# Six numbers in a DMA issue table: where a scan kernel loads its B rows and its next input, on one core

## The chip, the cores and the metric

The kernel runs on one core of one Trainium2 chip. The metric is the device time of one execution in microseconds; before the change three executions gave 3994.58, 3995.63 and 3997.25 us, median 3995.63. Everything is float32.

## What is computed

A Mamba-like layer and a gated feed-forward layer, each with a residual and a layer norm, on 16 sequences of 1024 tokens and 256 features. The part around the change is the selective scan:

```python
proj = xi @ W_x.T + b_x
delta = jax.nn.softplus(proj[..., :DI])          # DI = 512 channels
B_ssm = proj[..., DI:DI + N]                     # N = 16 states
C_ssm = proj[..., DI + N:]
dA = jnp.exp(delta[..., None] * -jnp.exp(A_log))
dBx = delta[..., None] * B_ssm[:, :, None, :] * xi[..., None]
def step(h, inp):
    da, dbx, c = inp
    h = da * h + dbx
    y = jnp.einsum('bdn,bn->bd', h, c)
    return (h, y)
...
y = (ys + xi * D) * silu(res)
x = layernorm(x + y @ W_out.T + b_out)
# then three "coupling" cycles of a small gelu net on x, and a second layernorm
```

## The kernel before, in words

The scan of one batch is cut into 64 units. A unit is one 128x1024 tile: 32 channels times 4 states on the partitions, all 1024 tokens in the free dimension. In the text units are numbered 0 to 63 within their batch, and "the boundary" is the place where unit 63 of a batch is followed by unit 0 of the next. For each unit t:

- ScalarE makes da = exp(delta_q * A) (L820);
- GpSimd makes dbx = u_q * b_quad (L1067), up to 7 units ahead, as the ring `work` has 7 slots; a slot is free once TensorE has reduced the unit 7 before;
- VectorE scans (L994);
- the product with C goes to VectorE (L1002) or, for the 26 units of a batch listed in `POOL_AT` (1, 4, 6, 8 to 12 and others, 58 to 61 among them), to GpSimd (L1074), which takes it 3 units later in its own order;
- TensorE sums the four states into y_sum (L731).

`b_quad` and `c_quad` hold four tiles each, j = 0 to 3: unit t reads tile j = t mod 4 of B and C. They stay for a whole batch and are reloaded from a scratch in DRAM at the boundary; tile j of B (called B0 to B3 here) can be loaded once dbx of unit 60 + j of the old batch is done, tile j of C (C0 to C3) once the product of unit 60 + j is done. Unit 0 of the new batch needs B0 and C0, unit 1 B1 and C1, and so on.

Beside the scan, the same loop position t carries the projections and convolution of the batch after, and the output projection (tasks "o"), the coupling cycles ("f") and the second norm ("e") of the batch before. Each engine walks its own list in the order of t; nothing moves at run time. The task tables give the position of each piece.

All DMAs of the loop are issued by one queue, SyncE (SP), in the order of t. A DMA whose wait is not satisfied holds all that stand behind it. At one t the order is that of the code: y and s_quad traffic, delta and u stores and loads, `yg` loads (L441), the x1 stores, the output, `x_res` (L515, the raw input x of the batch, 1 MB into the tile `big`), the gate stores (L405), the x_feat load, and last, for j = 0 to 3 in turn, B tile j and C tile j (L446). `LB_AT`, `LC_AT` and `XRES_AT` are the positions of those. x_res waits for `e_ready`, the end of the last "e" task of the batch before the last, since that task reads `big`; the next reader of x_res is the first "o" task, 5 positions into the next batch.

```python
def load_b(nb, j):
    sp.wait_ge(bc_stored, 64 * (nb + 1))
    if nb:
        sp.wait_ge(dbx_ready, PERIOD * nb - PHASE + j + 1)
    load_rows(j, b_quad, 0, b_in_)
```

Of the kernel before, what the change touches and what calls it, by code (L numbers as in the profile page):

```python
# [86 lines left out]
RESST_AT = (4, 28, 47, 61)  # L87
X1ST_AT = (15, 16)
RES_IN_AT = 28
XRES_AT = 66  # L90
OUT_AT = (64, 64)
XFEAT_AT = 48
BCST_AT = 54
LB_AT, LC_AT = (55, 55, 60, 60), (61, 62, 61, 63)
SILU_AT = (8, 32, 45, 55)


# [55 lines left out]
def batch_at(t, position):  # L153

    f, rest = divmod(t - position, PERIOD)
    return f if rest == 0 and 0 <= f < BATCH else None
# [60 lines left out]
def build(nc, x, xT, weights, vectors, out):  # L217
# [7 lines left out]
    with ExitStack() as ctx:  # L225
# [139 lines left out]
        def _(sp):  # L365
# [105 lines left out]
            for t in range(FIRST, END):  # L471
# [30 lines left out]
                for h in range(2):  # L502
                    if (f := batch_at(t - PERIOD, OUT_AT[h])) is not None:
                        sp.wait_ge(e_norm, 4 * f + 2 * h + 2)
                        for r in range(2):
                            sp.dma_start(out[f, h * L:(h + 1) * L, :].rearrange("(n r p) c -> r p n c", p=P, r=2)[r],
                                         oT[:, r, h * L:(h + 1) * L].rearrange("p (n c) -> p n c", n=2)) \
                              .then_inc(out_done[h], 16)
                if (f := batch_at(t, XRES_AT)) is not None:
                    if f == 0:  # L510
# [639 lines left out]
```

## Time and profile before

| | |
|---|---|
| median of 3 executions | 3995.63 us |
| the profiled execution's own time | 3995.63 us |
| its span, first to last instruction | 3993.8 us |
| mean granted TensorE clock | 0.943 |
| GpSimd (POOL) busy | 3652.9 us, 91% |
| TensorE (PE) busy | 3525.4 us, 88% |
| VectorE (DVE) busy | 3426.8 us, 86% |
| ScalarE (ACT) busy | 2959.9 us, 74% |
| DMA | 630.05 MB, 158 GB/s mean, 47.3% of 16 engines |

Four engines are close to full and hand each other tiles of 1 to 2.4 us, so the busy shares alone don't say which one sets the time: the waits and the chain of work do. The profiled execution lies at the median, and 1.8 us of its time lie around the span.

### The profile page before, as it was taken

How to read it: one execution, taken by the hardware profiler on the slowest of the kernel's cores; microseconds unless marked ns; L12 is line 12 of the kernel's file. 1: busy time of each engine (PE TensorE's matmuls, PEld its weight loads, DVE VectorE, ACT ScalarE, POOL GpSimd, SP SyncE). 2: the span in 40 equal slices, each digit the busy share in tenths (PEclk: the TensorE clock that was granted, in tenths of full speed). 3: DMA queues.
4: the chain of work that ended last, by engine and by line, in shares of the span. 5: the costliest groups of instructions: out<-in, count | busy, mean ns of one | idle time of the engine just before them, and what ended most of it. 6: DMA issues, size and time to landing. Idle time of an engine off the chain costs nothing.

```text
span 3993.8 us, 51746 instructions
## 1 busy us (share of the span) xinstructions
PE 3525.4 (88%) x18776; PEld 1616.0 (40%) x18776; DVE 3426.8 (86%) x2508; ACT 2959.9 (74%) x3918; POOL 3652.9 (91%) x1668
## 2 busy tenths in 40 slices
PE   7669989899999989989899999989999899997767
PEld 3224353443434334353443534334353444434234
DVE  4988988989898898988889898898989989898871
ACT  4547868778687877868778786877868778786753
POOL 4999999999999999999999999999999999999870
PEclk9779999999999999999999999999999999998888
DMA  5344464543636455373543636355373543546321
GB/s 184 132 162 146 152 208 142 186 136 135 211 124 207 146 176 162 129 226 124 186 147 138 196 124 219 134 183 161 123 232 122 191 158 135 178 148 198 120 93 37
DMA packets 329647, 630.05 MB, mean 158 GB/s; under 512 B 27953, under 2 KB 226609, under 8 KB 329137
## 3 DMA queue, kind: packets, MB, share of 16 engines
q1 hardware_dynamic: 329392, 626.74, 47.3%
q8 instruction: 150, 2.46, 0.3%
q14 instruction: 105, 0.85, 0.1%
HBM read 456.76 MB, written 169.87 MB: 157 GB/s over the span
## 4 chain that ended last, share of the span: by engine, by line
PE 38%; ACT 20%; POOL 14%; DVE 13%; issue 7%; DMA 6%; SPq 2%; DVEq 0%; ACTq 0%; POOLq 0%
POOL work L1067 8%; DVE da L994 7%; ACT L756 7%; ACT da L820 6%; PE banks L600 6%; PE banks L606 5%; POOL work L1074 4%; PE banks L591 4%; PE banks L637 4%; PE banks L613 4%; PE y_sum L731 3%; PE banks L685 3%; DMA c_quad<-bc_scratch 3%; DMA u_q<-u_scratch 3%; PE banks L691 3%
## 5 line engine op out<-in xcount | busy, mean ns | idle before, releaser
L1067 POOL TENSOR_TENSOR work<-u_q,b_quad 128x1024 f32<-128x1024 f32 x1024 | 2394.6, 2367 | 96.2 <-DMA u_q<-u_scratch 64.3
L820 ACT ACTIVATE da<-delta_q,neg_a 128x1024 f32<-128x1024 f32 x1024 | 1126.2, 1112 | 549.3 <-DVE work L1002 433.2
L994 DVE TENSOR_TENSOR_SCAN da<-da,work 128x1024 f32<-128x1024 f32 x608 | 1389.5, 2285 | 132.9 <-ACT da L820 123.4
L1074 POOL TENSOR_TENSOR work<-work,c_quad 128x1024 f32<-128x1024 f32 x416 | 983.3, 2364 | 9.0 <-DVE work L994 8.5
L994 DVE TENSOR_TENSOR_SCAN work<-da,work 128x1024 f32<-128x1024 f32 x416 | 946.1, 2278 | 34.3 <-ACT da L820 30.1
L731 PE MATMUL y_sum<-work,v_all 128*32 128x256 f32 x8192 | 608.9, 399 | 266.9 <-DVE work L1002 143.3
L1002 DVE TENSOR_TENSOR work<-da,c_quad 128x1024 f32<-128x1024 f32 x608 | 744.1, 1224 | 53.0 <-DMA c_quad<-bc_scratch 29.0
L756 ACT ACT_TABLE_LOAD x563 | 722.3, 1283 | 14.5 <-DMA v_all<-in_vectors 4.0
L731 PEld LDWEIGHTS y_sum<-work,v_all 128*32 128x32 f32 x8192 | 201.1, 110 | 725.9 <-issue 252.5
L613 PE MATMUL banks<-xi,w_all 128*128 128x512 f32 x1024 | 480.2, 613 | 9.4 <-ACT g_act L801 5.1
L600 PE MATMUL banks<-xi,taps 128*128 128x512 f32 x984 | 451.7, 605 | 0.0
L685 PE MATMUL banks<-oT,w_all 128*128 128x512 f32 x768 | 398.9, 648 | 7.7 <-POOL oT L1085 7.7
L591 PE MATMUL banks<-x_feat,w_all 128*128 128x512 f32 x512 | 271.5, 669 | 31.3 <-ACT big L791 22.1
L606 PE MATMUL banks<-x_feat,w_all 128*128 128x512 f32 x512 | 273.9, 675 | 26.4 <-DVE big L1017 25.7
L613 PEld LDWEIGHTS banks<-xi,w_all 128*128 128x128 f32 x1024 | 188.6, 193 | 260.0 <-issue 238.1
L600 PEld LDWEIGHTS banks<-xi,taps 128*128 128x128 f32 x984 | 178.9, 190 | 240.7 <-issue 240.3
L791 ACT ACTIVATE big<-banks,v_all 128x512 f32<-128x512 f32 x336 | 219.3, 685 | 69.3 <-PE banks L685 49.3
L1092 POOL TENSOR_TENSOR soft<-delta,xi 128x1024 f32<-128x1024 f32 x64 | 151.0, 2359 | 112.9 <-DVE delta L1027 112.9
L637 PE MATMUL banks<-w_all,yg 128*128 128x256 f32 x1024 | 244.1, 382 | 0.0
L685 PEld LDWEIGHTS banks<-oT,w_all 128*128 128x128 f32 x768 | 139.8, 202 | 191.7 <-issue 179.9
L637 PEld LDWEIGHTS banks<-w_all,yg 128*128 128x128 f32 x1024 | 196.4, 192 | 27.1
L722 PE MATMUL y_sum<-xi,diag_d 128*32 128x256 f32 x2048 | 167.7, 400 | 33.6 <-DVE s_quad L974 33.6
(86 smaller groups left out, 3175.8 us busy)
## 6 DMA issues: line engine op xcount, KB each, us to landing
delta_q<-delta_scratch SPq DMA_DIRECT2D x256, 512.0 KB, 5.6
u_q<-u_scratch SPq DMA_DIRECT2D x256, 512.0 KB, 6.0
delta_scratch<-delta SPq DMA_DIRECT2D x64, 512.0 KB, 2.7
u_scratch<-soft SPq DMA_DIRECT2D x64, 512.0 KB, 3.3
b_quad<-bc_scratch SPq DMA_DIRECT2D x64, 512.0 KB, 4.5
c_quad<-bc_scratch SPq DMA_DIRECT2D x64, 512.0 KB, 7.3
s_quad<-res_scratch SPq DMA_DIRECT2D x128, 256.0 KB, 3.9
y_scratch<-s_quad SPq DMA_DIRECT2D x128, 256.0 KB, 3.3
```

The source lines that it names most:

```text
L600: mm = pe.matmul(banks[:, bank, to:], taps[:, m, k, :], xi[:, nb % 2, m, half * L + to - s:half * L + L - s], start=k == 3, stop=k == 0)
L606: mm = pe.matmul(banks[:, bank, :], w_in[:, k, DI + m * P:DI + m * P + P], x_feat[:, k, half * L:half * L + L], start=k == 0, stop=k == 1)
L613: mm = pe.matmul(banks[:, bank, :], w_x[:, k, m * P:m * P + P], xi[:, nb % 2, k, half * L:half * L + L], start=k == 0, stop=k == 3)
L637: mm = pe.matmul(half, yg[:, n % 2, k, r * P:r * P + P], w_out[:, k, :], start=False, stop=k == 3)
L685: mm = pe.matmul(shared, w1[:, k, m * P:m * P + P], oT[:, k, half * L:half * L + L], start=k == 0, stop=k == 1)
L731: mm = pe.matmul(y_sum[GROUP * i:GROUP * i + GROUP, cols], fold, work[:, un % WORK, QT * i:QT * i + QT], start=False, stop=done)
L756: nc.scalar.preload_act_table_set(name)
L820: act.activation(da[:, t % 2, :], delta_q[:, slot, :], ACT.Exp, scale=neg_a[:, t % PERIOD:t % PERIOD + 1]).then_inc(da_ready, 1)
L994: dve.tensor_tensor_scan(dst, da[:, t % 2, :], work[:, slot, :], 0.0, ALU.mult, ALU.add) \
L1002: dve.tensor_tensor(work[:, slot, :], da[:, t % 2, :], c_quad[:, j, :], ALU.mult).then_inc(prod_dve, 1)
L1067: pool.tensor_tensor(work[:, slot, :], u_q[:, copied, :], b_quad[:, j, :], ALU.mult) \
L1074: pool.tensor_tensor(work[:, un % WORK, :], work[:, un % WORK, :], c_quad[:, un % PHASE, :], ALU.mult) \
```

## The change

```diff
-XRES_AT = 66
+XRES_AT = 62
-LB_AT, LC_AT = (55, 55, 60, 60), (61, 62, 61, 63)
+LB_AT, LC_AT = (59, 55, 57, 63), (61, 62, 61, 63)
```

Only the order of issues on SyncE changes; the lists of the other four engines are the same, instruction by instruction. The first batch's own B and C loads come from another table and stay. The change acts at the 15 boundaries between batches, and x_res also moves for the last batch.

SyncE ahead of a boundary, before (`bc_scratch` holds B and C in DRAM, `soft` is the u tile, `s_std` the gates):

```order
L446 DMA b_quad<-bc_scratch 128x1x1024 x2
L375 DMA delta_scratch<-delta 128x1024
L428 DMA y_scratch<-s_quad 128x2x256
L418 DMA s_quad<-res_scratch 128x2x256
L383 DMA u_scratch<-soft 128x1024
L391 DMA delta_q<-delta_scratch 128x1x1024
L400 DMA u_q<-u_scratch 128x1x1024
L446 DMA b_quad<-bc_scratch 128x1x1024 x2
L391 DMA delta_q<-delta_scratch 128x1x1024
L400 DMA u_q<-u_scratch 128x1x1024
L405 DMA res_scratch<-s_std 32x4x256 x4
```

The same place now:

```order
L446 DMA b_quad<-bc_scratch 128x1x1024
L375 DMA delta_scratch<-delta 128x1024
L428 DMA y_scratch<-s_quad 128x2x256
L418 DMA s_quad<-res_scratch 128x2x256
L383 DMA u_scratch<-soft 128x1024
L446 DMA b_quad<-bc_scratch 128x1x1024 x2
L391 DMA delta_q<-delta_scratch 128x1x1024
L400 DMA u_q<-u_scratch 128x1x1024
L391 DMA delta_q<-delta_scratch 128x1x1024
L400 DMA u_q<-u_scratch 128x1x1024
L405 DMA res_scratch<-s_std 32x4x256 x4
```

Before, the pairs were B0, B1 and then B2, B3. Now B1 stands alone, the pair behind the u store is B2, B0, and B3 has left this place.

SyncE right behind it, before (`in_x` is the raw input, so L515 is x_res):

```order
L446 DMA c_quad<-bc_scratch 128x1x1024 x4
L428 DMA y_scratch<-s_quad 128x2x256
L506 DMA out<-oT 128x2x256 x4
L418 DMA s_quad<-res_scratch 128x2x256
L400 DMA u_q<-u_scratch 128x1x1024
L391 DMA delta_q<-delta_scratch 128x1x1024
L441 DMA yg<-y_scratch 32x4x256 x4
L515 DMA big<-in_x 128x8x256
L391 DMA delta_q<-delta_scratch 128x1x1024
```

The same place now:

```order
L446 DMA c_quad<-bc_scratch 128x1x1024 x2
L515 DMA big<-in_x 128x8x256
L446 DMA c_quad<-bc_scratch 128x1x1024
L446 DMA b_quad<-bc_scratch 128x1x1024
L446 DMA c_quad<-bc_scratch 128x1x1024
L428 DMA y_scratch<-s_quad 128x2x256
L506 DMA out<-oT 128x2x256 x4
L418 DMA s_quad<-res_scratch 128x2x256
```

The C tiles go in the order C0, C2, C1, C3 in both. x_res now stands between C2 and C1, and B3 between C1 and C3. In the last batch, where no B and C follow, x_res moves from behind the first four `yg` loads to ahead of the last y store and the output of the batch before.

## Rows read from the trace of the kernel before

**Rows 1.** Waits of the whole run: us in total, times, longest us
```profile
DVE work L1002 <- DMA c_quad<-bc_scratch: 29.0, 16, 4.8
POOL work L1067 <- PE y_sum L731: 19.4, 15, 3.3
PE banks L632 <- DMA big<-in_x: 13.4, 2, 13.1
POOL work L1067 <- DMA b_quad<-bc_scratch: 12.0, 2, 10.5
```

**Rows 2.** Chain of work that ended last, at one boundary: start us, us, what
```profile
2194.56 2.32 POOL work L1067
...
2196.95 0.51 SPq L446
...
2201.88 6.19 DMA c_quad<-bc_scratch
...
2208.09 1.24 DVE work L1002
```

**Rows 3.** Timeline of SyncE, same boundary: start us, us, engine, line, DMA
```profile
2194.52 2.94 SPq L446 DMA_DIRECT2D b_quad<-bc_scratch  x2
...
2201.88 3.16 SPq L446 DMA_DIRECT2D c_quad<-bc_scratch  x4
...
2217.45 0.43 SPq L515 DMA_DIRECT2D big<-in_x  x1
```

**Rows 4.** Timeline of GpSimd, boundary and after: idle before in brackets
```profile
2196.82 2.36 POOL L1074 TENSOR_TENSOR work<-work,c_quad 128x1024 f32<-128x1024 f32 x1
2199.12 2.36 POOL L1067 TENSOR_TENSOR work<-u_q,b_quad 128x1024 f32<-128x1024 f32 x1
...
2203.74 9.31 POOL L1067 TENSOR_TENSOR work<-u_q,b_quad 128x1024 f32<-128x1024 f32 x4
...
2229.21 2.35 POOL L1074 TENSOR_TENSOR work<-work,c_quad 128x1024 f32<-128x1024 f32 x1
...
2234.61 2.36 POOL L1067 TENSOR_TENSOR work<-u_q,b_quad 128x1024 f32<-128x1024 f32 x1 [0.73 <-PE y_sum L731]
...
2255.43 2.37 POOL L1067 TENSOR_TENSOR work<-u_q,b_quad 128x1024 f32<-128x1024 f32 x1
```

**Rows 5.** Timeline of VectorE: the scans of units 3 and 15
```profile
2215.88 2.29 DVE L994 TENSOR_TENSOR_SCAN da<-da,work 128x1024 f32<-128x1024 f32 x1
...
2258.75 2.29 DVE L994 TENSOR_TENSOR_SCAN da<-da,work 128x1024 f32<-128x1024 f32 x1
```

**Rows 6.** Timeline of TensorE: end of the last "e" task; a later reduction
```profile
2202.55 0.61 PE L672 MATMUL banks<-v_all,big 128*128 128x128 f32 x4
...
2233.86 1.50 PE L731 MATMUL y_sum<-work,v_all 128*32 128x256 f32 x24
```

**Rows 7.** Source L446, 2201.8 to 2204.8: the four C loads
```profile
DMA to landing us min/median/max: 6.2/6.8/7.4
```

**Rows 8.** Source L391, 2217.9 to 2218.2: the delta load issued next behind x_res
```profile
DMA to landing us min/median/max: 10.8/10.8/10.8
```

**Rows 9.** Stretches: busy time of each engine, clock, DMA share, GB/s
```profile
2204.00:2208.00 4.00, 1.66 (x28) 0.48 (x20) 3.05 (x3) 1.12 (x1) 4.00 (x2) 1.00 1.06 410
...
2220.00:2224.00 4.00, 4.00 (x24) 1.51 (x23) 3.90 (x3) 1.76 (x2) 4.00 (x2) 1.00 1.12 282
```

**Rows 10.** Timeline of SyncE in the last batch
```profile
3872.31 1.94 SPq L441 DMA_DIRECT2D yg<-y_scratch  x4
3874.29 0.43 SPq L515 DMA_DIRECT2D big<-in_x  x1
```

**Rows 11.** Timeline of TensorE in the last batch: last "e" task, first "o" task
```profile
3864.88 0.61 PE L672 MATMUL banks<-v_all,big 128*128 128x128 f32 x4
...
3880.49 1.19 PE L632 MATMUL banks<-big,v_all 128*128 128x256 f32 x2 [13.13 <-DMA big<-in_x]
...
3882.33 3.58 PE L637 MATMUL banks<-w_all,yg 128*128 128x256 f32 x8
```

**Rows 12.** Source L441, 3872 to 3874.2: the four yg loads
```profile
DMA to landing us min/median/max: 2.9/3.2/3.5
```

## The prediction

> **What bounds the kernel now.** I read the waits first, then the chain of work across one boundary, then the timelines of the four engines around it, and last the landing times of single DMAs. The waits show that DMA is seldom waited for: the C loads cost VectorE 29.0 us in 16 waits, the x_res load cost TensorE 13.4 us in 2 waits, of which one is 13.1, and the B loads cost GpSimd 12.0 us in 2 waits, both in the first batch [rows 1]. So at the 15 boundaries no B load is late today, and C0 is late by (29.0 - 4.8) / 15 = 1.6 us each.
>
> The chain at the boundary shows why C0 is late [rows 2]. GpSimd ends dbx of unit 63 at 2196.88; only then does SyncE get past the wait of B3 and issue it (2196.95). Behind B3 stand a delta load, a u load and four gate stores, so C0 is issued at 2201.88 and lands 6.19 us later. The data C0 must not overwrite was free earlier: the GpSimd product of unit 60 ends at 2196.82 + 2.36 = 2199.18 [rows 4]. VectorE's product of unit 0 starts at 2208.09, on the landing.
>
> From there the work is handed round between GpSimd, TensorE and VectorE. What matters is how far GpSimd runs ahead, since it makes dbx. Unit 3's dbx is the third of the four in a row that begin at 2203.74, so it starts at 2208.4 and ends 2210.7, and its scan starts at 2215.88: 5.2 us ahead [rows 4, 5]. By unit 15 the lead is gone: dbx ends 2255.43 + 2.37 = 2257.80, the scan starts 2258.75, 0.95 us later [rows 4, 5]. In between GpSimd has one pause, 0.73 us here, on TensorE's reduction; over the run (19.4 - 3.3) / 14 = 1.15 us [rows 1, 4]. GpSimd can thus be late by 0.95 + 1.15 = 2.1 us after a boundary before VectorE's scan of unit 15 is late too.
>
> **The change part by part.** (a) B3 leaves the place ahead of C0. C0 then waits for 2199.18 and is issued at 2199.3 at the earliest, 2.6 us sooner than 2201.88 [rows 3]. That removes the 1.6 us of VectorE's wait, if nothing else comes late behind it.
>
> (b) B2 and B0 now go out behind the u store and ahead of the delta and u loads of unit 0. B2 waits for dbx of unit 62: three GpSimd operations of 2.31 us before 2199.12, so 2192.2 [rows 4]. B0 follows at 2192.9; with the 6.2 us of the quickest C load [rows 7] it lands at 2199.1, as unit 0's dbx starts (2199.12): nothing, or a few tenths. The u load of unit 0 now has two 512 KB transfers in front of it, each 0.524 MB / 410 GB/s = 1.3 us [rows 9]; I cost it at 1.9 us of GpSimd's time at unit 0. It adds nothing to the sum, since (c) holds GpSimd longer three units on; without (c), 1.9 us would still fit in the 2.1 us of lead.
>
> (c) B3 and x_res. x_res can go when the last "e" matmul is done, 2202.55 + 0.61 = 2203.2 [rows 6], and now stands ahead of C1, B3 and C3. C1 waits for GpSimd's product of unit 61, which ends as the four dbx begin, 2203.74; B3 is issued about 2204.5, where C3 was. Unit 3's dbx wants it at 2208.4. Today's C3, fourth of a row issued from 2201.88 to 2205.04 [rows 3], takes the longest of the four, 7.4 us [rows 7], and lands at 2211.9. B3 takes that place with 1 MB more in front. x_res moves in 1 KB pieces; the stretch in which it is moved today runs at 282 GB/s, so it costs 1.049 MB / 282 GB/s = 3.7 us of a busy queue, whose share there is 1.12 [rows 9]. Against it C0 and C2 start 2.6 us earlier, of which I count 2.1 as won. B3 lands at 2211.9 + 3.7 - 2.1 = 2213.5, and unit 3's dbx is late by D = 2213.5 - 2208.4 = 5.1 us.
>
> Bounds of D: if B3 lands as the quickest C load, 2204.5 + 6.2 = 2210.7, D = 2.3; if it lands as the load issued next behind x_res today, 10.8 us after its issue [rows 8], 2215.3, D = 6.9. The second is nearer in kind (a load behind x_res), the first in place; 5.1 is my value between.
>
> What D costs: dbx of units 3 to 14 has lead enough on VectorE's side, but at unit 15 the loss is D - 2.1 = 3.0 us. On TensorE's side the GpSimd product of unit 10 (Pool ends 2231.56 [rows 4]) is wanted about 2234.4, inside the x24 reduction [rows 6]: a lead of 2.8, so 2.3 us late, no worse. I take 2.9 per boundary. It isn't given back later, as the chain goes on from those scans into the norm and the coupling net, which start that much later. The 1.6 us of (a) are not to be had as well: with C0 in time, the scans and reductions only reach the late dbx sooner. Boundaries: 15 x 2.9 = +43.5 us, bounds 15 x 0.2 = +3 and 15 x 4.8 = +72.
>
> A rule of the Trainium skill bears on the size of this. Its page "DMA: Bandwidth & Descriptors" (Specifications and the cost components under it) prices a DMA at about 2.0 us plus bytes / 436 GB/s. By it x_res would occupy the queue for 2.4 us and not 3.7, D would be 3.8, and the whole would come to 4015 us. The row at 282 GB/s in the stretch of 1 KB pieces is slower than that, and I go by the row.
>
> (d) In the last batch x_res is waited for 13.13 us [rows 11], as it stands behind the output and the yg loads. Now it is issued when the last "e" task ends, 3864.88 + 0.61 = 3865.5 [rows 11], and lands with today's 6.2 us (3874.29 [rows 10] to 3880.49 [rows 11]) at 3871.7. TensorE then still needs yg: the last of the four loads is issued at 3873.8 [rows 10] and lands 3.2 to 3.5 us later [rows 12], 3877.2. The first yg matmul starts there and not at 3882.33: -5 us. Bounds: -3 (if the queue is slower) to -6.
>
> (e) x_res at the other boundaries was not waited for (one wait of 0.3 us), so having it earlier brings nothing.
>
> Sum on the profiled execution: 3995.6 + 43.5 - 5 = 4034 us; that execution is the median itself.
>
> **The rivals.** R1, the lead covers B3 and the chain's repair is kept: C0's 1.6 us come off 15 times, the tail gives 5: 3995.6 - 24 - 5 = 3967 us. For it: the chain does run through B3's wait and C0's landing [rows 2]. Against it: 1 MB and C1 stand ahead of B3, which has 3.9 us from issue to need, less than any landing of rows 7. The Trainium skill (same page, Queues, rings and completion order) says descriptors are consumed in ring order on each engine while a later DMA may complete before an earlier one; if the second half ruled, B3 could pass x_res, and this would be the case. The 10.8 us of the load behind x_res [rows 8] speak for the first half.
>
> R2, a wash: D near its lower bound, loss up to 0.7 us a boundary, tail -5: 3991 to 4001 us, say 3996.
>
> R3, GpSimd is the bound throughout and nothing absorbs: the whole 5.1 us are lost 15 times, 3995.6 + 76 - 5 = 4067 us. Its 91% busy speak for it; its pauses on VectorE's and TensorE's work speak against.
>
> **How the numbers follow.** The forecast with its bounds (D from 3 to 6.9) has 0.72, R3 0.06, R1 0.12, R2 0.10. A measurement of this kernel tells 0.2%, 8 us, from no change. Slower: 0.72 + 0.06 + a little of R2 = 0.79; same 0.09; faster 0.12. The range goes from 4001, just above R2, to 4064, D at its upper bound.
>
> **What would show it.** In the profile of the changed kernel GpSimd should wait for b_quad at 15 boundaries, about 60 to 75 us in all (less where it has first waited for u_q at unit 0), and VectorE's waits for c_quad should fall from 29 to about 5. VectorE or TensorE should wait for GpSimd around units 8 to 16. x_res should be waited for no longer in the last batch. The forecast is wrong if B3 lands within 6 us of its issue, or if GpSimd's wait is there but the next boundary comes no later.

## The result, and the profile after

| | before | after |
|---|---|---|
| median | 3995.11 us (3993.9 to 3997.25, 4 runs) | 4060.4 us (4059.07 to 4061.28, 4 runs) |
| ratio | | 1.0163, 95% interval 1.0145 to 1.018 |
| the profiled execution: time, span | 3995.63, 3993.8 us | 4058.33, 4056.5 us |
| mean granted TensorE clock | 0.943 | 0.942 |
| GpSimd busy | 3652.9 us | 3652.9 us |

The changed kernel is slower by 65 us, 62.7 us in the two profiled spans. GpSimd works exactly as long as before, so all of the difference is waiting. The waits of the whole run, after (us in total, times, longest us):

```profile
PE y_sum L731 <- POOL work L1074: 211.6, 94, 8.0
POOL work L1067 <- DMA u_q<-u_scratch: 94.7, 48, 4.1
POOL oT L1084 <- DVE big L1017: 80.1, 2, 62.3
POOL work L1067 <- DMA b_quad<-bc_scratch: 68.2, 17, 10.6
DVE work L1002 <- DMA c_quad<-bc_scratch: 4.8, 1, 4.8
POOL work L1067 <- PE y_sum L731: 3.5, 1, 3.5
```

Before, the same lines for b_quad, c_quad and y_sum read 12.0, 29.0 and 19.4 us [rows 1], and the others:

```profile
PE y_sum L731 <- POOL work L1074: 123.0, 66, 7.9
POOL work L1067 <- DMA u_q<-u_scratch: 64.3, 35, 3.8
POOL oT L1084 <- DVE big L1017: 84.9, 2, 66.8
```

C0 is repaired: VectorE's wait for it is down to the first batch's own 4.8. GpSimd has two new waits at every boundary. Summed from its timeline by unit, the wait for u_q at unit 0 is 31.2 us in 15 boundaries (4.0 before) and the one for b_quad (B3) at unit 3 is 56.2 us in 15 (none before). Its pause at unit 11, where it waited for TensorE's reduction, is gone (-16 us), and so are 4.8 us of the tail. 27.2 + 56.2 - 16 - 4.8 = 62.6 us, the difference of the spans; GpSimd's other waits moved by about 3 us or less each and nearly cancel. So GpSimd tells where the time went: 5.56 us of new hold per boundary, of which its own pause gave 1.1 back and nothing else anything.

One boundary after, the one that [rows 2 to 6] show before. SyncE (start us, us, engine, line, DMA):

```profile
2224.12 1.17 SPq L446 DMA_DIRECT2D b_quad<-bc_scratch  x2
...
2226.29 0.51 SPq L400 DMA_DIRECT2D u_q<-u_scratch  x1
...
2231.03 1.85 SPq L446 DMA_DIRECT2D c_quad<-bc_scratch  x2
2234.84 0.40 SPq L515 DMA_DIRECT2D big<-in_x  x1
2239.47 0.52 SPq L446 DMA_DIRECT2D c_quad<-bc_scratch  x1
2240.08 0.56 SPq L446 DMA_DIRECT2D b_quad<-bc_scratch  x1
```

GpSimd at the same place (in brackets the idle time before, and what ended it):

```profile
2228.61 2.35 POOL L1074 TENSOR_TENSOR work<-work,c_quad 128x1024 f32<-128x1024 f32 x1
2234.74 2.36 POOL L1067 TENSOR_TENSOR work<-u_q,b_quad 128x1024 f32<-128x1024 f32 x1 [3.78 <-DMA u_q<-u_scratch]
2237.06 2.34 POOL L1074 TENSOR_TENSOR work<-work,c_quad 128x1024 f32<-128x1024 f32 x1
2239.36 4.67 POOL L1067 TENSOR_TENSOR work<-u_q,b_quad 128x1024 f32<-128x1024 f32 x2
2248.00 4.67 POOL L1067 TENSOR_TENSOR work<-u_q,b_quad 128x1024 f32<-128x1024 f32 x2 [3.98 <-DMA b_quad<-bc_scratch]
```

And the landings of the DMAs issued from 2230 to 2241 (median us from issue to landing in the last column):

```profile
big<-in_x SPq DMA_DIRECT2D x1, 1024.0 KB, 9.2
b_quad<-bc_scratch SPq DMA_DIRECT2D x1, 512.0 KB, 7.8
```

Read them together. The u load of unit 0, behind B2 and B0, lands 8.4 us after its issue and holds GpSimd for 3.78 (more than at most boundaries, whose mean is 31.2 / 15 = 2.1). The hold moves everything that GpSimd does next, and so the product of unit 61, which ends at 2237.06 + 2.34 = 2239.40. C1 waits for that, goes out at 2239.47, and B3 stands behind C1: 2240.08 + 7.8 = 2247.9, where unit 3's dbx begins. Before, dbx of unit 3 followed its neighbours without a gap [rows 4].

TensorE after, some 25 us later:

```profile
2267.57 0.64 PE L731 MATMUL y_sum<-work,v_all 128*32 128x256 f32 x8
2271.25 1.93 PE L731 MATMUL y_sum<-work,v_all 128*32 128x256 f32 x16 [3.04 <-POOL work L1074]
2273.11 5.84 PE L613 MATMUL banks<-xi,w_all 128*128 128x512 f32 x8
```

Before, the same 24 reduction matmuls (units 4, 6 and 7) ran as one row of 1.50 us [rows 6] and this followed:

```profile
2235.29 3.70 PE L613 MATMUL banks<-xi,w_all 128*128 128x512 f32 x8
```

Now TensorE waits 3.04 us for GpSimd's product of unit 6, and what comes behind the wait is slow: 5.84 us for the eight matmuls that took 3.70. The table by stretches, after, shows why (PEclk is the last column but two):

```profile
2266.00:2270.00 4.00, 2.21 (x16) 1.27 (x14) 2.97 (x2) 3.97 (x5) 4.00 (x3) 1.00 0.28 79
2270.00:2274.00 4.00, 2.75 (x17) 1.10 (x18) 0.75 (x2) 1.43 (x2) 4.00 (x3) 0.58 0.71 184
2274.00:2278.00 4.00, 4.00 (x7) 1.61 (x6) 3.96 (x6) 2.09 (x7) 4.00 (x2) 0.57 0.00 0
```

The clock is at its upper level (2.4 GHz) up to the wait, close to the lower one (1.2 GHz) for most of the two stretches after it, and at 1.00 again by the stretch from 2278. Before, the stretch that holds this place stood at 1.00:

```profile
2234.00:2238.00 4.00, 4.00 (x31) 1.81 (x26) 2.54 (x6) 2.44 (x7) 3.39 (x2) 1.00 0.69 184
```

Averages over 14 boundaries say how much that is. I cut the time from one boundary (end of dbx of unit 63) to the next at two events of TensorE: the end of the first "o" task, which stands just ahead of this reduction, and the end of the eight matmuls of the first projection task "d" behind it.

```
us, mean of 14 boundaries   to "o" end   to "d" end   to next boundary   whole
before                         37.93         5.06          195.44        238.44
after                          36.85        10.34          195.72        242.92
```

TensorE reaches the reduction 1.1 us sooner than before (I put this down to C0 in time, less the hold at unit 0), and loses 5.3 us within these few rows: 3.2 of waiting, 2.0 of slow clock. 4.2 of the 4.5 us that a boundary loses are there by the end of that task.

That alone would make the slow clock a part of the loss. The kernel before shows another place, some 20 us on, that matters more: the reduction of unit 11. GpSimd and TensorE before:

```profile
2253.11 2.37 POOL L1074 TENSOR_TENSOR work<-work,c_quad 128x1024 f32<-128x1024 f32 x1
2255.53 0.64 PE L731 MATMUL y_sum<-work,v_all 128*32 128x256 f32 x8 [0.22 <-POOL work L1074]
```

GpSimd's product of unit 11 ends at 2255.48, and TensorE is already waiting for it. It does so at all 15 boundaries before (3.4 us in all), so this product has no lead at all: TensorE starts 0.05 us behind its end. The product of unit 6 has a lead of 3.1 us (both are means of 14 boundaries). GpSimd's pause at unit 11's own dbx is its last room before this product. So a hold at units 0 to 3, less that pause, should move the reduction of unit 11 by its full size, whatever happens at unit 6. After the change the product of unit 11 ends 4.25 us later behind the boundary than before and its reduction starts 4.4 us later, beside a loss of 4.5. The experiments below tell the two places apart.

### The profile page after: what moved, and what is told of

It reads as the page before. It is cut to its first block and busy times, and to the rows that moved or that the text cites. A ratio compares the mean times of both kernels' runs of the same rounds, so it can differ in the third digit from the quotient of the medians.

```text
span 4056.5 us, 51746 instructions
## 1 busy us (share of the span) xinstructions
PE 3541.0 (87%) x18776; PEld 1618.5 (40%) x18776; DVE 3431.3 (85%) x2508; ACT 2960.6 (73%) x3918; POOL 3652.9 (90%) x1668
## 5 line engine op out<-in xcount | busy, mean ns | idle before, releaser
L731 PE MATMUL y_sum<-work,v_all 128*32 128x256 f32 x8192 | 619.1, 403 | 331.3 <-POOL work L1074 211.6
L613 PE MATMUL banks<-xi,w_all 128*128 128x512 f32 x1024 | 496.6, 630 | 9.4 <-ACT g_act L801 5.1
L606 PE MATMUL banks<-x_feat,w_all 128*128 128x512 f32 x512 | 276.5, 680 | 26.7 <-DVE big L1017 25.9
L591 PE MATMUL banks<-x_feat,w_all 128*128 128x512 f32 x512 | 256.2, 637 | 29.7 <-ACT big L791 20.5
L637 PE MATMUL banks<-w_all,yg 128*128 128x256 f32 x1024 | 245.3, 383 | 4.4 <-DMA yg<-y_scratch 4.4
L637 PEld LDWEIGHTS banks<-w_all,yg 128*128 128x128 f32 x1024 | 197.2, 193 | 32.3 <-DMA yg<-y_scratch 5.1
```

The costliest lines, as they stand in the source:

```text
L606: mm = pe.matmul(banks[:, bank, :], w_in[:, k, DI + m * P:DI + m * P + P], x_feat[:, k, half * L:half * L + L], start=k == 0, stop=k == 1)
L613: mm = pe.matmul(banks[:, bank, :], w_x[:, k, m * P:m * P + P], xi[:, nb % 2, k, half * L:half * L + L], start=k == 0, stop=k == 3)
L637: mm = pe.matmul(half, yg[:, n % 2, k, r * P:r * P + P], w_out[:, k, :], start=False, stop=k == 3)
L731: mm = pe.matmul(y_sum[GROUP * i:GROUP * i + GROUP, cols], fold, work[:, un % WORK, QT * i:QT * i + QT], start=False, stop=done)
```

## The experiments

All are against the kernel before on the same chip; the times of the kernel before were 3999.38 us (the first four runs), 3996.86 (the next four) and 3996.76 (the last two). "Hold" is GpSimd's idle time at units 0 (for u) and 3 (for B3), summed over the 15 boundaries; in the table by boundary the 4.0 us of before are taken off.

**x_res alone moves.** Against the kernel before:

```diff
-XRES_AT = 66
+XRES_AT = 62
```

> Only x_res moves (position 62); the B loads stay as in the kernel before. Theory A (what counts is how long GpSimd is held at a boundary, less its pause of 1.15 us at unit 11): B3 is issued ahead of x_res and is in time, the u load of unit 0 is untouched, C1 may hold GpSimd for about 1 us at its product of unit 1, which the pause takes up; the last batch gains 4 to 5 us. 3988 to 3995 us, GpSimd's waits for b_quad stay at 12 us. Rival B (the 1 MB in the busy DMA queue delays everything behind it, whatever the B loads do): 15 to 25 us slower than before, 4010 to 4020 us.

Measured: 3995.58 us, ratio 0.9995 [0.9985, 1.0004]. The waits:

```profile
PE banks L632 <- DMA big<-in_x: 5.1, 1, 5.1
POOL work L1074 <- DMA c_quad<-bc_scratch: 12.6, 12, 1.7
POOL work L1067 <- PE y_sum L731: 14.1, 12, 2.5
```

The last batch's wait falls from 13.1 to 5.1 us and the tail gets shorter. In exchange GpSimd's own product of unit 1 waits for C1 behind x_res, 1.05 us in 12 boundaries. Its pause for y_sum shrinks by 4 to 5 us, and by GpSimd's wait at oT the tail gained 6.7 us, while the span fell by 2.7 only: the boundaries lost about 0.3 us each, which the tail hides. So 1 MB ahead of C1 costs little by itself, beside the 4.5 us a boundary of the whole change.

**The B tiles alone move.** Against the kernel before:

```diff
-LB_AT, LC_AT = (55, 55, 60, 60), (61, 62, 61, 63)
+LB_AT, LC_AT = (59, 55, 57, 63), (61, 62, 61, 63)
```

> Only the B loads move (59, 55, 57, 63); x_res stays at 66. Theory A (time lost at a boundary = GpSimd's hold there less 1.15 us, nothing of it absorbed later): the u load of unit 0 still holds GpSimd about 1.8 us more (27 us in all), B3 lands about 3.7 us earlier than in the changed kernel and holds it for 0 to 1 us (up to 15 us in all); 1.8 + 0.5 - 1.15 = 1.2 us a boundary, 15 boundaries, about 4013 us. Rival (the recorded lead of 2.1 us, pause and scan lead together, absorbs it, and C0 in time gives 1.6 us): 3972 to 3996 us.

Measured: 4035.65 us, ratio 1.0102 [1.0085, 1.0119]. Hold for u 32.4 us in 15, for B3 25.6 in 15. The same boundary on GpSimd:

```profile
2215.03 2.37 POOL L1067 TENSOR_TENSOR work<-u_q,b_quad 128x1024 f32<-128x1024 f32 x1 [2.41 <-DMA u_q<-u_scratch]
...
2225.50 4.67 POOL L1067 TENSOR_TENSOR work<-u_q,b_quad 128x1024 f32<-128x1024 f32 x2 [1.16 <-DMA b_quad<-bc_scratch]
```

The time lies 23 us above the nearer of the two expectations, mostly since B3's hold is 1.7 us a boundary and not 0.5. More than half of the loss of a boundary (2.5 of 4.5 us) needs no move of x_res. x_res adds (56.2 - 25.6) / 15 = 2.0 us to B3's hold, not 3.7. With x_res at its old place TensorE, which comes sooner to its first "o" task, now waits for it there too: 12.4 us at 10 boundaries, beside 0.3 before. TensorE at the reduction of unit 11:

```profile
2271.91 0.64 PE L731 MATMUL y_sum<-work,v_all 128*32 128x256 f32 x8 [2.12 <-POOL work L1074]
```

**B2 and B0 ahead of the u load, nothing else late.** Against the kernel before, B3 being only behind the u load and still ahead of C0:

```diff
-LB_AT, LC_AT = (55, 55, 60, 60), (61, 62, 61, 63)
+LB_AT, LC_AT = (59, 55, 57, 60), (61, 62, 61, 63)
```

> The B loads at (59, 55, 57, 60), x_res at 66: B2 and B0 go out ahead of the delta and u loads of unit 0, B3 stays ahead of the C loads. It measures the u load's part by itself. Theory A: GpSimd waits for u_q 27 us more over the run, at unit 0; loss 15 x (1.8 - 1.15) = 10 us, plus what C0 is later by: B3 waits for a dbx of unit 63 that is not later, so nothing: 4005 us. Rival (the u load's delay is within the lead): 3990 to 3999 us.

Measured: 4011.86 us, ratio 1.0043 [1.0028, 1.0058]. Hold for u 30.7 us in 15, for B3 none:

```profile
POOL work L1067 <- DMA u_q<-u_scratch: 97.4, 44, 4.0
DVE work L1002 <- DMA c_quad<-bc_scratch: 15.6, 13, 4.1
```

TensorE at the reduction of unit 11:

```profile
2261.03 0.64 PE L731 MATMUL y_sum<-work,v_all 128*32 128x256 f32 x8 [1.05 <-POOL work L1074]
```

1.8 us of hold at unit 0 cost 0.8 to 1 us a boundary by themselves, although the C0 wait was halved. The prediction had let 1.9 us fit in the lead. At the reduction of unit 6 TensorE waits at only 2 of the 15 boundaries here and its eight matmuls take 3.70 us: the loss arises without the wait and the slow clock of that place.

**B3 one position later, nothing else.** Against the kernel before:

```diff
-LB_AT, LC_AT = (55, 55, 60, 60), (61, 62, 61, 63)
+LB_AT, LC_AT = (55, 55, 60, 61), (61, 62, 61, 63)
```

> The B loads at (55, 55, 60, 61), x_res at 66: only B3 moves, from ahead of the gate stores to between C2 and C1. C0 is issued at the end of GpSimd's product of unit 60 and B3 about 1.5 us later, with no 1 MB ahead. Theory A (GpSimd's holds alone set the time): no new hold, C0's wait is not one of GpSimd's, so at most the pause at unit 11 can go: 3978 to 3996 us. Rival (the chain through C0 is worth its whole wait, 1.6 us a boundary): 3971 us, VectorE's waits for c_quad fall from 29 to about 5 us. If B3 lands too late for unit 3, GpSimd waits for b_quad more than 12 us in all and the time is above 3996 us.

Measured: 3987.32 us, ratio 0.9972 [0.9962, 0.9981]. B3 now goes out behind C0 and C2 and ahead of C1.

```profile
POOL work L1067 <- DMA b_quad<-bc_scratch: 23.5, 14, 10.9
```

The C0 wait is down to 7.9 us, the hold for B3 is 11.0 us in 12 boundaries (the rest of the row is the first batch), and the kernel is faster. This is the repair that the change was after, at nearly no price. The product of unit 6 ends 0.65 us later behind the boundary than before, within its lead, and costs nothing.

**TensorE kept busy through its wait.** Against the changed kernel, extra matmuls whose result is overwritten by the next task, at the place of the wait. The profile shows the six as twelve instructions; they take 5.42 us, twice what the expectation gives them.

```diff
+                if PERIOD < t < UNITS and t % PERIOD == 6:
+                    ahead = ("d", t // PERIOD, 2)
+                    await_bank(BEFORE[ahead])
+                    for _ in range(6):
+                        pe.matmul(banks[:, BANK_OF[ahead], :], w_x[:, 0, P:2 * P], xi[:, (t // PERIOD) % 2, 0, 0:L],
+                                  start=True, stop=True)
```

> The changed kernel with 6 extra 128x512 matmuls on TensorE (2.6 us at full clock, result overwritten) at unit position 6 of every batch but the first, right ahead of the reduction of unit 6, where TensorE now idles for GpSimd's product and comes out at half clock. Theory C (the fall of the clock is what turns the late product into a loss beyond the 2.1 us of lead): the first delta matmuls take 3.7 us again instead of 4.8 in the mean, and 15 x 0.5 to 15 x 1.0 us come back: 4044 to 4053 us against 4060. Rival (GpSimd's holds alone set the time, TensorE's clock only fills a wait): 4058 to 4064 us.

Measured: 4046.15 us, ratio 1.0114 [1.0095, 1.0132], where the change has 1.0163. So 81 us of added work made it faster, by 14 us between the medians and by 20 between the ratios. The same place on TensorE (line numbers of the kernel itself):

```profile
2254.71 5.42 PE L752 MATMUL banks<-xi,w_all 128*128 128x512 f32 x12
2260.05 1.07 PE L731 MATMUL y_sum<-work,v_all 128*32 128x256 f32 x16
2261.06 3.70 PE L613 MATMUL banks<-xi,w_all 128*128 128x512 f32 x8
```

The holds are still there (29.8 and 54.2 us in 15), the wait is not, and the eight matmuls take 3.70 us as before the change. By the cuts above, "o" end to "d" end takes 10.55 us, nearly the 10.34 of the changed kernel: 5.42 us of added work found room in the wait and in what the clock had cost. That much shows that the slow matmuls hang on TensorE's idling there. It does not show that the slow clock costs time: TensorE is no sooner at the end of "d", and at unit 11 the product is 4.0 us late and the reduction 4.25, though nothing ran slowly at unit 6. The time fell in the range of the clock theory, but not by its mechanism. The 0.9 us a boundary that the run wins appear behind "d" (194.73 us to the next boundary for 195.72): 0.2 of them are holds that were shorter in this profile, 0.4 GpSimd's shorter wait for delta at unit 29 (64.3 us in 16 for 70.4), which hangs on TensorE's later tasks. Which of those it is was not separated.

**The same matmuls in the kernel before.** The control for the last run:

> The kernel before, with the same six extra matmuls at position 6 of every batch but the first that the run warm put into the changed kernel; nothing else differs, the loads stand as before. The question is whether those matmuls bring time by themselves or only where TensorE had waited. Clock theory: the kernel before shows no wait of TensorE for the product at position 7 and its first down-projection task at a boundary already takes 3.70 us, so there is nothing to give back; the extra 5.4 us of TensorE in 15 batches lie in time in which it waits anyway or cost a little. Ratio to the kernel before 0.999 to 1.006, 3993 to 4021 us beside 3997; the eight matmuls of that task 3.7 us as before. Rival (the extra matmuls help everywhere, and the 14 us that warm gained on the changed kernel tell nothing of the late product): a ratio of 0.995 to 0.998, about 3977 to 3989 us.

Measured: 4078.96 us, ratio 1.0205 [1.0181, 1.023]. I expected nearly no difference, and neither side had this. The same place on TensorE:

```profile
2282.59 5.42 PE L752 MATMUL banks<-xi,w_all 128*128 128x512 f32 x12
```

15 x 5.42 = 81 us added, 82 lost between the medians (96 between the profiled executions; this one is the slowest of its four). My expectation said that this lies in time in which TensorE waits anyway; there is none. TensorE before has no idle time in brackets from 2222 to 2239:

```profile
2228.48 0.70 PE L632 MATMUL banks<-big,v_all 128*128 128x256 f32 x2
...
2232.03 1.89 PE L637 MATMUL banks<-w_all,yg 128*128 128x256 f32 x8
```

So in the kernel before TensorE has no room here either: work that is put in is lost whole. It then comes to the reduction of unit 11 5.9 us later than before, 1.9 behind GpSimd's product, and never waits for it. In the kernel before, GpSimd and TensorE thus reach that reduction together, and whichever is made late carries its lateness on.

**C1 behind B3.** Against the changed kernel. (The expectation speaks of the product of unit 1; the one that C1 waits for is that of unit 61.)

```diff
-LB_AT, LC_AT = (59, 55, 57, 63), (61, 62, 61, 63)
+LB_AT, LC_AT = (59, 55, 57, 62), (61, 63, 61, 63)
```

> The changed kernel with one position moved: C1 behind B3 (B loads 59, 55, 57, 62; C loads 61, 63, 61, 63; x_res 62). Theory D (B3 is late because C1, ahead of it, waits for GpSimd's product of unit 1 of the row that the u load has already delayed, so that the two holds add): B3 is issued right behind x_res, some 4 us sooner, GpSimd's wait for b_quad falls from 68 to about 25 us, the u load's hold stays; 4015 to 4030 us. Rival (the 1 MB of x_res in the queue is the whole reason, as my prediction had it): B3 gains only C1's 1.3 us, 15 x 1.3 = 20 us, 4040 us or more.

Measured: 4036.29 us, ratio 1.009 [1.0076, 1.0104]. Holds 31.8 and 32.8 us in 15; the time lies between the two expectations. SyncE and GpSimd at the boundary:

```profile
2217.58 0.40 SPq L515 DMA_DIRECT2D big<-in_x  x1
2218.07 0.70 SPq L446 DMA_DIRECT2D b_quad<-bc_scratch  x1
2220.98 1.16 SPq L446 DMA_DIRECT2D c_quad<-bc_scratch  x2
...
2226.90 4.67 POOL L1067 TENSOR_TENSOR work<-u_q,b_quad 128x1024 f32<-128x1024 f32 x2 [1.37 <-DMA b_quad<-bc_scratch]
```

B3 no longer stands behind C1's wait: it goes out 2.9 us ahead of C1, right behind x_res. B3's hold falls by 1.6 us, not by that whole time, as it then travels together with x_res and lands 8.8 us after its issue for 7.8. It is issued 0.49 us behind x_res and lands 1.2 to 2.1 us behind it at each of 14 boundaries, never ahead. C1's wait was a part of the hold, then, and not all of it.

**B0 back at its old place.** Against the changed kernel. (The expectation names the places wrongly: B0 stands at 55 with B1, as in the kernel before, and B2 at 57 as in the change. What it says of the number of loads ahead of the u load holds.)

```diff
-LB_AT, LC_AT = (59, 55, 57, 63), (61, 62, 61, 63)
+LB_AT, LC_AT = (55, 55, 57, 63), (61, 62, 61, 63)
```

> The changed kernel, with B0 back behind the delta and u loads (issue position 57 for B0, B2 stays at 55, B1 55, B3 63, C and x_res as changed): one 512 KB load fewer ahead of the u load. Theory (the two holds of GpSimd add, as each delays what the next stands behind): the hold for u at unit 0 falls from 1.8 us to 0.6 to 1.0, the hold for B3 at unit 3 stays at 3.4 to 3.9 us, since B3's issue moves up with the product ahead of it by no more than the queue gives back; loss per boundary about 3.4 to 3.9 instead of 4.3, 4040 to 4050 us, ratio 1.011 to 1.014 to the kernel before where the change has 1.016. Rival (the prediction's own step: what is taken from the first hold is added to the second, the time B3 lands being fixed by the queue): the u hold falls as much and the B3 hold rises as much, to 4.6 to 4.9 us, time unchanged at 4057 to 4064 us, ratio 1.015 to 1.017.

Measured: 4038.68 us (4037.61 to 4048.34), ratio 1.01 [1.0083, 1.0117]; its profiled execution, with a span of 4046.6, is the slowest of its four. Holds 10.9 and 61.0 us in 15: the first fell by 1.35 us a boundary, the second rose by 0.32. Had the landing of B3 been fixed by the queue, as the prediction's step has it, all of the 1.35 would have come back in the second. A quarter did. The hold for B3, 4.07 us a boundary, lies between the two expectations and nearer to the first. The holds add, nearly.

**Two kernels to keep.** Against the kernel before:

```diff
-XRES_AT = 66
+XRES_AT, XRES_LAST_AT = 66, 62
-LB_AT, LC_AT = (55, 55, 60, 60), (61, 62, 61, 63)
+LB_AT, LC_AT = (55, 55, 60, 61), (61, 62, 62, 63)
...
-                if (f := batch_at(t, XRES_AT)) is not None:
+                f = BATCH - 1 if t == PERIOD * (BATCH - 1) + XRES_LAST_AT else batch_at(t, XRES_AT)
+                if f is not None and (f < BATCH - 1 or t == PERIOD * f + XRES_LAST_AT):
```

This is best1: B3 is second, behind C0 alone, and x_res is early only in the last batch. best2 leaves C2 at 61, so that B3 is third, behind C0 and C2.

> B loads at (55, 55, 60, 61), C loads at (61, 62, 62, 63), x_res at 66 but at 62 in the last batch: the order at a boundary is C0, B3, C1, C2, C3. Against the run in which only B3 moved (ratio 0.997), B3 lands 1.3 us sooner and no longer holds GpSimd (11 us there), and the last batch gains 4 to 5 us. Theory A (loss = hold, less what the pause takes up): up to 8 us better than that run by B3, 4 by the tail: ratio 0.994 to 0.996. Rival (GpSimd's hold at unit 3 was already covered): 0.996, the tail alone.

> The run in which only B3 moved (B loads 55, 55, 60, 61) with x_res at 62 in the last batch alone. It measures the last batch's part by itself: both theories, 4 to 5 us less than that run, ratio 0.996.

Measured: best1 3968.52 us, ratio 0.9922 [0.9909, 0.9935]; best2 3978.98 us, ratio 0.9946 [0.9933, 0.9959]. Both gain more than expected. SyncE and GpSimd of best1 at the boundary:

```profile
2179.34 0.62 SPq L446 DMA_DIRECT2D c_quad<-bc_scratch  x1
2180.06 0.58 SPq L446 DMA_DIRECT2D b_quad<-bc_scratch  x1
2182.90 1.80 SPq L446 DMA_DIRECT2D c_quad<-bc_scratch  x3
...
2182.76 9.32 POOL L1068 TENSOR_TENSOR work<-u_q,b_quad 128x1024 f32<-128x1024 f32 x4
```

C0 and then B3 go out as soon as their data are free, and the four dbx run without a gap, as in the kernel before [rows 4]. No other kernel of the case has both. best1 is the fastest and beats both kernels.

The profiles side by side. "Loss" is the span less that of the kernel before, with the change of the tail (GpSimd's wait at oT) taken out, over 15. "Late 11" is how much later than before GpSimd's product of unit 11 ends behind the boundary, and the last two columns are TensorE's waits for GpSimd at the reductions of units 6 and 11 (before: 0 and 0.23), means of 14 boundaries.

```
us per boundary   hold u  hold B3    both    loss  both - loss   late 11   wait 6   wait 11
best1              -0.16     0.04   -0.12   -1.73         1.61     -1.47     0         0.64
best2              -0.09     0.74    0.64   -0.72         1.36     -0.62     0.07      1.53
b3_61               0.09     0.73    0.82   -0.32         1.14     -0.39     0.07      1.27
b0_early            1.78     0       1.78    0.81         0.97      0.57     0.12      1.58
lb_only             1.89     1.71    3.60    2.53         1.07      2.36     1.33      1.46
c1_behind           1.85     2.19    4.04    2.79         1.25      2.73     2.44      1.00
b0_home             0.46     4.07    4.53    3.75         0.78      3.29     3.14      0.52
after               1.81     3.75    5.56    4.50         1.06      4.25     3.24      0.55
warm                1.72     3.61    5.34    3.61         1.73      4.04     0         0.27
```

Six kernels (b3_61 to after) lose their holds all but 0.8 to 1.25 us: the size of GpSimd's old pause at unit 11, 16.1 / 15 = 1.07 us a boundary. The loss follows the lateness of the product of unit 11 within 0.5 us in all nine kernels. It does not follow TensorE's wait at unit 6: b0_early loses 0.8 us with almost none of it, warm 3.6 with none. And where TensorE has waited and run slowly at unit 6, it waits less at unit 11, as both waits are for the same late GpSimd. In the changed kernel TensorE starts the reduction of unit 11 4.44 us later than before, for a product 4.25 late: no more than 0.2 us is left there for the slow clock as a term of its own. What best1, best2 and warm win beyond hold and pause lies in GpSimd's other waits and was not separated.

## Why the prediction was right, and where it was not

The forecast was 4034 us, slower with 0.79, range 4001 to 4064. The sign and the place were right, the size too small: +38 forecast, +65 measured, near the upper end.

(a) C0 issued sooner: right. Its wait went from 29.0 to 4.8 us as written, and best1 shows what it is worth when nothing comes late behind it: -28 us with the tail, 3968.5, the mechanism and nearly the number of R1 (3967).

(b) The hold at unit 0: the mechanism was right and its size too (1.9 forecast, 1.8 more than before). What failed is the next sentence, "It adds nothing to the sum, since (c) holds GpSimd longer three units on". B3's issue stands behind C1, C1 behind GpSimd's product of unit 61, and that product behind the hold. So the second hold starts from a time that the first has moved. b0_home showed it: 1.35 us less of the first gave 0.32 more of the second. And "1.9 us would still fit in the 2.1 us of lead" fell with b0_early: ratio 1.0043, about 0.8 to 1 us lost.

(c) B3 behind x_res: D was 5.1 us in the forecast. The B3 hold alone is 3.75, with the other one it is 5.56. The row that was forecast, GpSimd's wait for b_quad of 60 to 75 us in all, reads 68.2, with 12.0 of them in the first batch. The term for x_res was too large: 3.7 us forecast, 2.0 measured as the difference of two kernels (after and lb_only); the B3 move without x_res gives 1.7. The price of the Trainium skill ("DMA: Bandwidth & Descriptors", Anatomy of one DMA, the two cost components), fitted there on DMAs that GpSimd issues while SyncE issues these, makes 2.4 us of x_res by its bytes, an estimate. That is nearer to the 2.0 than the 3.7 that I took from a stretch at 282 GB/s: the trace shows 382 GB/s mean from 2230 to 2241, the stretch in which x_res is issued here. From issue to landing x_res took 9.2 us there, where the page's whole price would be 4.4, an estimate. The page's rule on the order of DMAs (Queues, rings and completion order), which carried R1, did not let B3 past x_res: B3 landed at 2247.9 and x_res at 2234.84 + 9.2 = 2244.0, and in c1_behind too B3 always landed behind it. That D came out near the whole hold was luck, two errors of opposite sign: x_res 1.7 too dear, and the first hold of 1.8 left out.

The lead is the term that carried most of the miss. The forecast let 2.1 us of D be covered: the pause, 1.15 us (1.07 when spread over all 15 boundaries), and 0.95 us between dbx and scan of unit 15. The pause was absorbed as written, the 0.95 was not, since the scan of unit 15 is not the place with the least lead. TensorE's reduction of unit 11 has none. The prediction did look at TensorE's side, but the product that ends at 2231.56 is unit 6's and not unit 10's as it says, and its lead of 2.8 us was taken for the whole side ("2.3 us late, no worse"). With the hold as measured, D - 2.1 would give 3.5 us; hold less pause gives 5.56 - 1.07 = 4.5, and 4.50 were lost. The route over unit 6 was right as far as it went: the product is 5.4 us later, its lead 3.1, the reduction 2.35 late. The slow clock behind that wait the forecast had priced at nothing; it takes 2.0 us of TensorE's time, but b0_early and lb_only lose all of hold less pause with 0.1 and 0.7 us of it at that place, and warm 3.6 of 4.3 us with none.

The sum by the steps as measured: 15 x 4.50 = 67.5, tail -4.8, together +62.7; forecast 15 x 2.9 = 43.5, tail -5. Of the 1.6 us a boundary between the two, about 0.5 is the hold (5.56 for 5.1), 1.0 the lead (1.07 for 2.1), and 0.1 the rounding of 3.0 to 2.9.

(d) The tail: forecast -5, by GpSimd's wait at oT -4.8, by TensorE's rows -4.0 (the first yg matmul starts 12.9 us behind the end of the last "e" matmul, 16.8 before [rows 11]). TensorE in the last batch, after:

```profile
3937.79 1.19 PE L632 MATMUL banks<-big,v_all 128*128 128x256 f32 x2 [4.55 <-DMA big<-in_x]
...
3944.26 3.78 PE L637 MATMUL banks<-w_all,yg 128*128 128x256 f32 x8 [4.43 <-DMA yg<-y_scratch]
```

x_res is still waited for, 4.55 us, where the prediction's list of signs had no wait any more, and landed 6.4 us after its issue at 3931.41; then yg is late too, as the prediction said.

(e) Right: earlier x_res brought nothing at the other boundaries, and in x_only neither.

R3 (4067 us, "nothing absorbs") came nearer in number, by another road: a full loss of 5.1 there, a hold of 5.56 of which 1.1 are absorbed here. R2 did not happen.

## What to carry to other kernels

When a transfer is late, ask what its issue waits for, and whether an earlier hold has moved that: two holds on one engine nearly add if the second issue hangs on the engine's own work. Before a lead is counted as cover, go through every consumer of the late engine's tiles up to the place where the lead is said to end, and take the smallest: here one reduction that already waited 0.2 us told more than a scan with 0.95 us to spare. A stretch in which an engine shows no idle time has no cover for work put into it. And the order of loads at a boundary follows the order of need and of release: C0, then B3 (best1) gave 0.8% with the early x_res of the last batch.

## What the runs showed of the hardware that I had not expected

- A wait of TensorE of 3.04 us was followed by stretches at a granted clock of 0.58 and 0.57, and eight 128x512 matmuls took 5.84 us instead of 3.70; over 15 boundaries their mean was 4.8 us (3.70 to 5.84). With 5.42 us of other matmuls in the place of the wait they took 3.70. In lb_only a wait of 2.12 us was enough: the clock of the stretch from 2274 to 2276 was 0.50, and eight 128x256 matmuls (L637) took 2.92 us instead of 1.89.
- One and the same block of 5.42 us of matmuls cost 82 us in 15 places in one kernel, all of its time, and went with a gain of 14 us in the other.
- A 1 MB load in 1 KB pieces ahead of a 512 KB load delayed what waited for it by 2.0 us, with the queue at 382 GB/s over the stretch, while it took 9.2 us itself from issue to landing. The 512 KB load, issued 0.49 us behind it in another kernel, landed behind it at each of 14 boundaries.
